# A vision-transformer block on one core: search keys loaded ahead of the first image tile, four search rounds in front instead of two

## What was changed

The keys (`flat`, both halves) and the sparsity are sent ahead of the first image tile and the token weights. `EARLY` becomes 4, and the plan of attention tiles 0 and 1 loses place 3 each. On TensorE the embeddings of tiles 0 and 1 move behind rounds 2 and 3. On ScalarE each `lift_hi` comes behind the count of its round. On VectorE the scalar steps from the sparsity to the rank are split: seven behind the first mask, five behind round 0; statistics of the class token come behind round 3.

```diff
--- before.py
+++ after.py
@@ -59,9 +59,9 @@
 ONES_COLS = ONES_CH * P
 SIGN_COLS = KEYS - ONES_COLS
 
-EARLY = 2
-
-ATTN_PLAN = [(0, 1, 2, 3), (0, 2, 3), (0, 1, 2, 3), (0, 1, 2, 3), (0, 1, 2, 3), (0, 1)]
+EARLY = 4
+
+ATTN_PLAN = [(0, 1, 2), (0, 2), (0, 1, 2, 3), (0, 1, 2, 3), (0, 1, 2, 3), (0, 1)]
 assert EARLY + TILES + sum(map(len, ATTN_PLAN)) == ROUNDS and len(ATTN_PLAN) == TILES - 2
 LAST_ROUNDS = len(ATTN_PLAN) - 1
 PROJECT_0 = 2
@@ -343,8 +343,8 @@
 
         @block.sync
         def _(sp):
+            sp.dma_start(flat[0:PATCHES, :], w1_flat.rearrange("(p r) n -> p (r n)", r=2)).then_inc(flat_in, 16)
             sp.dma_start(x_sb[:, 0], x_t[0]).then_inc(x_in[0], 16)
-            sp.dma_start(flat[0:PATCHES, :], w1_flat.rearrange("(p r) n -> p (r n)", r=2)).then_inc(flat_in, 16)
             sp.dma_start(x_sb[:, 1], x_t[1]).then_inc(x_in[1], 16)
             sp.dma_start(h0c[:], cls_tok.partition_broadcast(BATCH)).then_inc(row_in, 16)
             sp.dma_start(rows3_sb[:], rows3.partition_broadcast(P)).then_inc(row_in, 16)
@@ -609,11 +609,11 @@
 
 
             pe.wait_ge(ones_set, 3)
-            embed(0, range(C))
             for r in range(EARLY):
                 count(r)
-                embed(1, range(3 * r, 3 * r + 3))
                 total(r)
+                if r >= EARLY - 2:
+                    embed(r - (EARLY - 2), range(C))
             pe.wait_ge(consts_in, 16)
             for t in range(TILES):
                 if 1 <= t < TILES - 1:
@@ -710,9 +710,9 @@
 
         @block.scalar
         def _(act):
-            act.dma_start(tokw_sb[:], tok_w).then_inc(tokw_in, 16)
             act.dma_start(q_sb[:], sparsity.partition_broadcast(P)).then_inc(q_in, 16)
             act.dma_start(flat[PATCHES:P, :], w2_t.rearrange("(p r) c n -> p (r c n)", r=2)).then_inc(flat_in, 16)
+            act.dma_start(tokw_sb[:], tok_w).then_inc(tokw_in, 16)
             act.dma_start(ri_sb[:], rows_ident).then_inc(consts_in, 16)
             act.dma_start(temp_rows_sb[:], temp_cols.partition_broadcast(P)).then_inc(attn_in, 16)
             act.dma_start(hcols_sb[:], head_cols).then_inc(attn_in, 16)
@@ -840,9 +840,10 @@
                 nc.scalar.activation(absw[:], flat[:], ACT.Abs, accum_out=asum_own[:]).then_inc(abs_done, 1)
 
             for r in range(EARLY):
-                lift_hi(r)
                 signs_of(r)
                 copy_part(r)
+                if r < 2:
+                    lift_hi(r)
             for t in range(TILES):
                 r = EARLY + t
                 signs_of(r)
@@ -1072,7 +1073,6 @@
 
 
 
-            dve.wait_ge(q_in, 16)
             steps = [0]
 
             def q_op(ins):
@@ -1083,18 +1083,23 @@
             def col(i):
                 return qs[:, i:i + 1]
 
-            q_op(nc.vector.tensor_scalar(col(0), q_sb[:], float(N_W - 1), None, ALU.mult))
-            q_op(nc.vector.tensor_scalar(col(1), col(0), ROUND_MAGIC, None, ALU.add))
-            q_op(nc.vector.tensor_scalar(col(1), col(1), ROUND_MAGIC, None, ALU.subtract))
-            q_op(nc.vector.tensor_tensor(col(2), col(1), col(0), ALU.is_gt))
-            q_op(nc.vector.tensor_tensor(col(2), col(1), col(2), ALU.subtract))
-            q_op(nc.vector.tensor_scalar(col(4), col(2), 0.0, float(N_W - 1), ALU.max, ALU.min))
-            q_op(nc.vector.tensor_scalar(col(8), col(4), 2.0, float(SIGN_COLS * PATCHES), ALU.mult, ALU.subtract))
-            q_op(nc.vector.tensor_tensor(col(3), col(0), col(2), ALU.subtract))
-            q_op(nc.vector.tensor_scalar(col(6), col(3), -1.0, 1.0, ALU.mult, ALU.add))
-            q_op(nc.vector.tensor_scalar(col(7), col(3), 0.0, None, ALU.is_gt))
-            q_op(nc.vector.tensor_tensor(col(7), col(2), col(7), ALU.add))
-            q_op(nc.vector.tensor_scalar(col(5), col(7), 0.0, float(N_W - 1), ALU.max, ALU.min))
+            def rank_to_keep():
+
+                dve.wait_ge(q_in, 16)
+                q_op(nc.vector.tensor_scalar(col(0), q_sb[:], float(N_W - 1), None, ALU.mult))
+                q_op(nc.vector.tensor_scalar(col(1), col(0), ROUND_MAGIC, None, ALU.add))
+                q_op(nc.vector.tensor_scalar(col(1), col(1), ROUND_MAGIC, None, ALU.subtract))
+                q_op(nc.vector.tensor_tensor(col(2), col(1), col(0), ALU.is_gt))
+                q_op(nc.vector.tensor_tensor(col(2), col(1), col(2), ALU.subtract))
+                q_op(nc.vector.tensor_scalar(col(4), col(2), 0.0, float(N_W - 1), ALU.max, ALU.min))
+                q_op(nc.vector.tensor_scalar(col(8), col(4), 2.0, float(SIGN_COLS * PATCHES), ALU.mult, ALU.subtract))
+            def rank_weights():
+
+                q_op(nc.vector.tensor_tensor(col(3), col(0), col(2), ALU.subtract))
+                q_op(nc.vector.tensor_scalar(col(6), col(3), -1.0, 1.0, ALU.mult, ALU.add))
+                q_op(nc.vector.tensor_scalar(col(7), col(3), 0.0, None, ALU.is_gt))
+                q_op(nc.vector.tensor_tensor(col(7), col(2), col(7), ALU.add))
+                q_op(nc.vector.tensor_scalar(col(5), col(7), 0.0, float(N_W - 1), ALU.max, ALU.min))
 
 
             words = flat[:, :].bitcast(U16).rearrange("p (n e) -> p n e", e=2)
@@ -1445,14 +1450,17 @@
 
 
             masks(0)
-            dve.wait_ge(row_in, 32)
-            stats_front(0)
-            aggr_front(0)
+            rank_to_keep()
             for r in range(EARLY):
                 next_cand(r)
                 next_masks(r)
                 if r == 0:
-                    norm_front(0)
+                    rank_weights()
+                if r == EARLY - 1:
+                    dve.wait_ge(row_in, 32)
+                    stats_front(0)
+                    aggr_front(0)
+            norm_front(0)
             for t in range(TILES):
                 take_tok(t)
                 stats_front(t + 1)
```

## What the kernel has to compute

```python
def _sparse_ternary_linear(x, W, b, sparsity):
    absW = jnp.abs(W)
    scale = jnp.mean(absW)
    thresh = jnp.quantile(absW, sparsity)
    q = jnp.sign(W) * (absW > thresh).astype(W.dtype)
    return jnp.einsum('bnd,hd->bnh', x, q * scale) + b

def attn(x, w_qkv, temp, w_out, b_out):            # 12 heads of 64
    w = (x @ w_qkv).reshape(b, n, h, -1).transpose(0, 2, 1, 3)
    norm = jnp.sqrt(jnp.sum(w * w, axis=2, keepdims=True))
    w_normed = w / jnp.maximum(norm, 1e-12)
    Pi = softmax(jnp.sum(w_normed * w_normed, axis=-1) * temp, axis=-1)
    Pi_norm = Pi / (jnp.sum(Pi, axis=-1, keepdims=True) + 1e-08)
    dots = jnp.einsum('bhn,bhnd->bhd', Pi_norm, w * w)[:, :, None, :]
    out = -(w * Pi[..., None]) / (1.0 + dots)
    return out.transpose(0, 2, 1, 3).reshape(b, n, -1) @ w_out + b_out

h = patches(x) @ tok_W + tok_b                     # 768 -> 192
h = concat([cls_tok, h], axis=1)
h = h + attn(layernorm(h), ...)
h = h + ffn(layernorm(h), ...)   # layernorm, ternary 192->768, gelu, layernorm, ternary 768->192
```

## Baseline

| | us |
|---|---|
| time, median of 2 runs (lowest to highest) | 198.38 (197.96 to 198.81) |
| the profiled execution | 197.02, its span 194.9 |
| PE / PE weight load busy | 156.6 / 143.1 |
| DVE busy | 140.3 |
| ACT / POOL busy | 96.4 / 72.1 |
| mean granted clock of TensorE | 0.881 of full speed |

### Its profile

How to read it: one execution, slowest core, us unless ns; L and a number is a source line. 1 busy time by engine, 2 the same in 40 slices (tenths; PEclk the granted TensorE clock), 3 DMA queues, 4 the chain that set the end, 5 groups by cost and what they waited for, 6 DMA issues and landing times.

```text
span 194.9 us, 4350 instructions
## 1 busy us (share of the span) xinstructions
PE 156.6 (80%) x1615; PEld 143.1 (73%) x1615; DVE 140.3 (72%) x392; ACT 96.4 (49%) x239; POOL 72.1 (37%) x153
## 2 busy tenths in 40 slices
PE   0707999977378969999999988466599899999980
PEld 0606999966268859988888878355499699997980
DVE  2334455567787996588989899989983688888551
ACT  1009475665765285748696632150845045673320
POOL 0002153576940013042424146316815173444652
PEclk9975799999955695599999999789669999999997
DMA  5799990000000000000000000000000001011001
GB/s 201 202 313 317 393 273 0 5 0 0 3 1 0 3 2 2 3 0 3 0 3 0 5 2 0 3 0 0 0 0 3 0 0 24 22 24 30 16 20 40
DMA packets 4406, 9.32 MB, mean 48 GB/s; under 512 B 1089, under 2 KB 2401, under 8 KB 4258
## 3 DMA queue, kind: packets, MB, share of 16 engines
q1 hardware_dynamic: 3586, 7.22, 12.1%
q10 hardware_dynamic: 800, 1.84, 3.1%
HBM read 8.25 MB, written 0.80 MB: 46 GB/s over the span
## 4 chain that ended last, share of the span: by engine, by line
PE 51%; DVE 22%; issue 8%; POOL 7%; DMA 6%; ACT 4%; ACTq 0%; POOLq 0%; DVEq 0%
PE ps_o L510 8%; DMA flat<-in_w_t 6%; PE ps_b L586 5%; PE ps_t L604 4%; PE ps_o L604 4%; PE ps_b L495 4%; PE ps_w L462 3%; PE ps_w L586 3%; PE ps_b L433 3%; DVE cmask L1110 3%; DVE ds L1250 2%; PE ps_c L408 2%; PE ps_l L433 2%; DVE wp L1237 2%; ACT signs L728 2%
## 5 line engine op out<-in xcount | busy, mean ns | idle before, releaser
L462 PE MATMUL ps_w<-hT_all,wqkv_sb 96*128 96x128 f32 (+1 forms) x192 | 31.5, 317 | 0.0
L462 PEld LDWEIGHTS ps_w<-hT_all,wqkv_sb 96*128 96x128 f32 x192 | 27.5, 220 | 0.7 <-issue 0.2
L510 PE MATMUL ps_o<-wout_sb,oT 128*128 128x192 f32 x96 | 23.5, 391 | 2.2 <-POOL oT L952 2.2
L408 PEld LDWEIGHTS ps_c<-twos_bf,cmask 128*128 128x128 bf16 x359 | 13.3, 99 | 16.3 <-DVE cmask L1110 14.5
L408 PE MATMUL ps_c<-twos_bf,cmask 128*128 128x2 bf16 x359 | 13.9, 165 | 13.3 <-DVE cmask L1110 12.1
L510 PEld LDWEIGHTS ps_o<-wout_sb,oT 128*128 128x128 f32 x96 | 19.0, 228 | 2.6 <-POOL oT L952 2.4
L495 PE MATMUL ps_b<-pi,ri_sb 128*128 128x132 f32 x96 | 17.6, 327 | 1.7 <-DVE pi L1226 1.7
L728 ACT ACTIVATE signs<-lo,cand 128x896 bf16<-128x896 uint16 x16 | 16.6, 1038 | 3.3 <-DVE cand L1118 2.8
L728 ACT ACTIVATE signs<-hi,cand 128x896 bf16<-128x896 uint16 x15 | 15.6, 1041 | 5.1 <-DVE cand L1118 4.8
L1118 DVE SCALAR_TENSOR_TENSOR cand<-ps_c,qs,base 128x1 f32<-128x1 f32 x31 | 6.6, 214 | 15.0 <-PE ps_c L418 14.5
L939 POOL TENSOR_TENSOR att<-ds,inv_sum 128x12 f32<-128x12 f32 x8 | 1.8, 222 | 41.6 <-DVE ds L1250 41.6
(11 more groups left out here) (192 smaller groups left out, 398.3 us busy)
## 6 DMA issues: line engine op xcount, KB each, us to landing
x_sb<-in_x_t SPq DMA_DIRECT2D x8, 384.0 KB, 15.1
out<-fin SPq DMA_DIRECT2D x16, 48.0 KB, 1.9
tokw_sb<-in_tok_w ACTq DMA_DIRECT2D x1, 576.0 KB, 4.7
flat<-in_w_flat SPq DMA_DIRECT2D x1, 576.0 KB, 10.3
flat<-in_w_t ACTq DMA_DIRECT2D x1, 576.0 KB, 11.3
wqkv_sb<-in_w_qkv SPq DMA_DIRECT2D x1, 576.0 KB, 15.8
wout_sb<-in_w_out SPq DMA_DIRECT2D x1, 576.0 KB, 18.6
w1t_sb<-in_w_t SPq DMA_DIRECT2D x1, 576.0 KB, 18.3
```

The costliest lines, as they stand in the source:

```text
L408: last = nc.tensor.matmul(cnt_part, cmask[:, k * P:(k + 1) * P], twos_bf[:, int(both), :], start=(k == 0), stop=(k == chunks - 1))
L462: last = nc.tensor.matmul(ps_w[:, c // 3, (c % 3) * n:(c % 3 + 1) * n], wqkv_sb[:, k, c * P:(c + 1) * P], hT_all[:, k, at:at + n], start=( ...
L510: last = nc.tensor.matmul(ps_o[:, 0:D], oT[:, t % 2, c, :], wout_sb[:, c, :], start=(c == 0), stop=(c == C - 1))
```

## A guess before measuring

VectorE (14.0 of 15.0 us), TensorE (9.4 of 9.6 in a later tile) and, ahead, a chain of waits from the key load bound it. 198.4 + 2 (front) + 3 (tiles 0 and 1) = 203.4; predicted 203 us, range 198.5 to 207.

## On the chip

Run time went up by 3.5%.

The changed kernel takes 206.11 us (median of 11 runs, 203.77 to 206.94), the kernel before 199.12 us beside it (10 runs, 197.13 to 201.10). The ratio is 1.035, 95% interval 1.029 to 1.041: slower by about 7 us. Medians here are of all runs, while each ratio uses only the runs of a kernel that lie within 1.5% of its fastest, so the two can differ. The profiled execution took 204.1 us with a span of 202.0 us, against a span of 194.9 us before.

What follows compares the result with a forecast made beforehand.

Steps and rivals of the forecast that it cites:

- Keys early: Front: keys sent first land at about 7.5 us instead of 13.0, a gain of 5.5 us.
- Two more rounds and the embedding in front: Front: added rounds and tile 0's embedding between rounds move the tile loop's start from 21.2 to near 23.5, 2 us lost.
- The forecast's own terms: Front: 5.5 us gained; against it two rounds of at least 1.9, two lengthened by half a microsecond each, embedding 3.6.
- The low keys lose their cover: Attention tiles 0 and 1: low keys' 4.1 us work moves from beside tile 2's projection to ahead of tile 1's norms; 3 us lost.
- The first term: Attention tiles 0 and 1: roughly 4 us for the moved low keys, plus 4.5 us for the projection back on the path.
- The second term: Attention tiles 0 and 1: two rounds of about 2.7 us each leave, set against the loss.
- The row maximum behind the weighting: Attention tiles 0 and 1: row maximum falls behind the weighting as place 3 is empty; no separate size given.
- The strongest way to the other side: Keys by 5.5 us, clock rising in first embedding: loop 2 us earlier; tiles 0 and 1 shorter by 3 us: 193.5 us.

## Afterwards

### Why the prediction was right, and which of its steps missed

The forecast was 203 us with a range of 198.5 to 207, slower; measured were 206.11 us against 199.12. The direction is right, and the loss was put at 4.6 us where it is 7.0.

The main cause of the measured outcome is where the turn from high to low keys stands. The smaller attention plan makes round 14 the last one of attention tile 0. The 4.1 us of VectorE work that turn the keys then stand ahead of the norms for which TensorE waits, and TensorE idles for 3.93 us. That is about 4 of the 7 us; the front lost 2.9 us, and the rounds that left tiles 0 and 1 gave too little back. With round 14 put back to the first place of tile 1, and with it one round less in tile 0 and the row maximum of tile 2 early again, the kernel took 198.78 us, with four rounds still in front. That is even with the kernel before (ratio 1.000, 0.995 to 1.006). With only the work of the low keys left out, the changed kernel took 199.60 us (ratio 1.016, 0.988 to 1.044).

- **Keys early (forecast: ready at 7.5, a gain of 5.5 us).** The gain is right in kind, too large in size: VectorE starts on the keys at 9.79 instead of 13.03, 3.2 us. The two halves landed 6.2 and 8.6 us after their issue. The estimate took the landing time of the token weights, 4.7 us, as a guide for two loads of that size.
- **Two more rounds and the embedding in front (forecast: the loop starts near 23.5, 2 us lost).** The loop starts at 24.60, 3.4 us late, and the row maximum of tile 0 is 2.9 us late. The forecast's own terms (5.5 us gained, 3.8, 1.0 and 3.6 lost) add up to 2.9 us lost and a start at 24.1, so the 23.5 does not follow from them. The embedding of tile 0 between rounds 2 and 3 was there as forecast (3.84 us), and the rounds took 2.1 us each. One term was left out: ScalarE's table load of 1.28 us. It used to run at 3.9 us, ahead of the wait for the keys. In the changed kernel a sign pass comes first, the load starts only when that wait is over, at 11.24, and the sign pass starts right behind it, at 12.53. With the loads in their old order, all else as changed, the load also stood behind the wait (14.34, keys at 12.90), so it is not the order of the loads that moves it. The Trainium skill, "ScalarE: Activation LUTs", section "What ACT_TABLE_LOAD costs", gives about 1283 ns for the load itself; the trace agrees (1.28 us). What the front loses is a matter of the rounds and not of the loads: with two rounds in front the new loads and order start the loop at 20.75, and the kernel takes 198.17 us.
- **The low keys lose their cover (forecast: 4 us, with a 4.5 us projection coming back, less 5.4 us for two rounds, 3 us in all).** The wait is the forecast one: TensorE idles 3.93 us beside the low keys, and VectorE 3.88 us beside the projection of tile 2. From the row maximum of tile 0 to that of tile 2 the loss came to 4.25 us (23.87 us before, 28.12 after). Both terms of the sum were too large, and their errors cancel for the most part, which is luck. The first term counts one thing twice. The work (4.1 us) and the projection (4.5 us) ran side by side; laid end to end they cost about 4 us more, the length of the shorter, and not the 8.5 of both. With the work left out, the logits of tile 1 came 4.0 us earlier after the row maximum of tile 0 (9.37 us against 13.37). Round 14 put back, with what moves along with it, is worth 6.5 us over the whole stretch (21.64 us against 28.12). The second term, the two rounds, gave back 2.2 us and not 5.4: with round 14 put back, and so two rounds fewer than before, the stretch takes 21.64 us against 23.87 before. Some of these 2.2 us may be the clock, 0.81 there against 0.71 before. I had priced a round at its whole distance to the next, 2.7 us, though in an attention tile most of that distance is the tile's own work, which stays when the round goes.
- **The clock (not in the forecast of these tiles).** With the low keys' work left out the whole stretch shrinks by 6.0 us, 2 more than the work is long, because the projection of tile 2 takes 2.48 us at a granted clock of 1.00 and not 4.56 us at 0.50. That this is the doing of the 3.93 us hole is not shown: before the change there was no hole, and the same projection took 4.52 us, at 0.50 between 61 and 65 us. With the work left out and round 14 in tile 1 it took 4.62 us at 0.50. Against the kernel before, the change hardly slowed this projection (4.56 us against 4.52). The Trainium skill, "TensorE: Matmul & The Clock Gate", section "What's actually happening", puts it so: "the default state is throttled, and activity releases the throttle." The trace in which the clock rose agrees, as TensorE was busy for all of the 2.03 us in which it did (mean 0.67 there, 1.00 behind). The trace with 4.62 us does not bear it out: TensorE was busy for all of the 4.00 us between 64 and 68, and the clock stayed 0.50.
- **The row maximum behind the weighting (forecast as part of the loss).** It is one: with the row maximum ahead in tiles 1 and 2 the stretch shrinks by 1.6 us and the kernel takes 202.98 us. Without the low keys' work the stretch is 22.1 us with the late row maximum and 21.9 in the other plan. This does not make it free there, as the first of the two had the projection that was 2.1 us faster.
- **The strongest way to the other side (193.5 us)** needed keys at 5.5 us and low keys hidden behind other waits. Neither came. The clock did rise in front, but behind the first embedding: that of tile 0 took 3.84 us, that of tile 1 2.20.

What stays open: why the clock rises ahead of the projection of tile 2 in one trace and in no other. And the ratio of the kernel with two rounds in front has a wide interval (0.968 to 0.996), so whether the new loads are a gain by themselves or nothing is not settled. Its trace leads by 1.0 us up to the row maximum of tile 2 and gives that back behind it, at a lower clock.

### What to carry to other kernels

When rounds of a chain move to another stage, everything that hangs on a certain round number moves too; look at that work first, and at what the other engines have to do at its new place. Here 4.1 us of work beside a projection of 4.1 us cost nothing that could be seen (21.64 us with it, 21.86 without), and put where the other engine waits for it, it cost its length. Two pieces that lose their overlap cost the shorter of them once, not both. Price a round that is taken out by what its engines would otherwise wait, not by the distance between two rounds. And before a difference between two traces is put down to one cause, look at the granted clock of both: here a clock that rose in one of them made 2 of the 6 us.

### What was unexpected of the hardware

The same twenty projection matmuls took 2.48 us in one trace and 4.10 to 4.62 us in seven others. They were at the low rate behind an idle time of 3.93 us (4.56 us) and without one (4.62 us), so the idle time ahead does not tell which rate comes. A table load can move onto the critical path by a swap of two ScalarE instructions, with no change of functions. And in the first 30 us the column of the granted clock reads 1.00 where the matmuls tell otherwise: twelve of the same embedding matmuls took 4.07 us with the loads in their old order and 2.20 in the changed kernel, both under 1.00. There the length of equal rows, not the column, shows the rate.
